# First experts: gates spread two experts ahead, the norm of the next group started earlier, other places for the late work

## The diff under test

The gates of expert e + 2 are spread right behind the mix of expert e (before: those of e + 1 ahead of it). The pre statistics of group g + 2 are taken at expert 6 of group g and aggregated at 7 (before: at expert 0 of group g + 1); turn, logits, gate steps, cut and rows move one expert forward. The post statistics are taken in two halves at experts 1 and 2, the post turn moves from expert 4 to 5, and `b` and `wh` go behind the mix. Group 1's pre norm uses bank 3 in place of 7. On GpSimd the skip addition goes behind the gate exponential. In the last stage the bias turn, copy and product go two experts later.

```diff
@@ -180,10 +180,18 @@

+        def norm_part_stats(dve, ch, i, g, mine, *ready):
+            held(dve, (ch.aggregated, GROUP * i), *ready)
+            for u in mine:
+                dve.bn_stats(ch.stats[:, u, :], x[:, GROUP * g + u, :]).then_inc(ch.stats_done, 1)
+
+
         def norm_stats(dve, ch, i, g, *ready, tiles=GROUP):
-            held(dve, (ch.aggregated, GROUP * i), *ready)
-            for u in range(tiles):
-                dve.bn_stats(ch.stats[:, u, :], x[:, GROUP * g + u, :]).then_inc(ch.stats_done, 1)
+            norm_part_stats(dve, ch, i, g, range(tiles), *ready)
+            norm_aggregate(dve, ch, i, tiles)
+
+
+        def norm_aggregate(dve, ch, i, tiles=GROUP):
             held(dve, (ch.stats_done, GROUP * i + tiles),
                  (ch.centred, GROUP * i - ch.elsewhere), (ch.var_done, i))
             for u in range(tiles):
@@ -1014,6 +1022,7 @@
             values_pe(pe, A, pairs - 1, 1, 3, 4)
             hidden_pe(pe, 0, 0, 3)
             spread_pe(pe, 0, 0)
+            spread_pe(pe, 0, 1)
             turn_back_pe(pe, A, pairs - 1, 1)

@@ -1108,11 +1117,16 @@
         AHEAD = 2
         W_A_AT = 5
         LAST = GROUPS - 1
-        PRE_AT = {"stats": 0, "turn": 2, "hi": 2, "lo": 2, "gates": 3, "rows": 7}
+        PRE_AT = {"stats": 6, "turn": 1, "hi": 1, "lo": 1, "gates": 2, "steps": 2, "cut": 5, "rows": 6}
         OUT_AT = 0
-        POST_AT = {"stats": 1, "turn": 4, "hi": 4, "lo": 4, "a": 5, "b": 6, "wh": 7}
-        POST_AT_LAST = {"stats": 1, "turn": 4, "hi": 4, "lo": 4, "b": 5, "wh": 6}
+        ALL_TILES, FRONT_TILES, REST_TILES = range(GROUP), range(GROUP // 2), range(GROUP // 2, GROUP)
+        POST_AT = {"stats": {1: FRONT_TILES, 2: REST_TILES}, "turn": 5, "hi": 5, "lo": 5, "a": 6, "b": 6, "wh": 7}
+        POST_AT_LAST = {"stats": {1: ALL_TILES}, "turn": 4, "hi": 4, "lo": 4, "b": 5, "wh": 6}
         SCORES_AT = {(2, 1): 0, (LAST, 2): 1, (LAST, 6): 2}
+
+
+        def pre_bank(g):
+            return FIRST_BANK if g == 1 else PRE_BANK

         def begun(g, e):
@@ -1126,11 +1140,13 @@
         def experts_pe(pe, g):
             for e in range(EXPERTS + 1):
                 if g < LAST and e == PRE_AT["turn"]:
-                    norm_turn(pe, pre, g + 1, PRE_BANK, (at[0].s["normed"], TILES))
+                    held(pe, (rows_copied, g + 1))
+                    norm_turn(pe, pre, g + 1, pre_bank(g + 1),
+                              *(((at[0].s["normed"], TILES),) if pre_bank(g + 1) == PRE_BANK else ()))
                 if g < LAST and e == PRE_AT["gates"]:
-                    gates_pe(pe, 0, g + 1, g + 1, PRE_BANK)
+                    gates_pe(pe, 0, g + 1, g + 1, pre_bank(g + 1))
                 if g < LAST and e == PRE_AT["rows"]:
-                    terms_turn_pe(pe, g + 1, PRE_BANK)
+                    terms_turn_pe(pe, g + 1, pre_bank(g + 1))
                 if g == 0 and e == W_A_AT:
                     w_a_pe(pe)
                 if g == 0 and e == EXPERTS - 1:
@@ -1141,12 +1157,16 @@
                     hidden_pe(pe, g, g, e + AHEAD)
                 elif g < LAST and EXPERTS <= e + AHEAD < EXPERTS + AHEAD:
                     hidden_pe(pe, g + 1, g + 1, e + AHEAD - EXPERTS)
-                if e + 1 < EXPERTS:
-                    spread_pe(pe, g, e + 1)
-                elif e + 1 == EXPERTS and g < LAST:
-                    spread_pe(pe, g + 1, 0)
                 if e < EXPERTS:
                     mix_pe(pe, g, e)
+                if e + 2 < EXPERTS:
+                    spread_pe(pe, g, e + 2)
+                elif g < LAST and e < EXPERTS:
+                    spread_pe(pe, g + 1, e + 2 - EXPERTS)
+                if g > 0 and e == post_at(g)["b"]:
+                    b_pe(pe, g - 1)
+                if g > 0 and e == post_at(g)["wh"]:
+                    wh_pe(pe, g - 1)
                 if e == OUT_AT and g > 0:
                     moe_turn_pe(pe, g - 1)
 
@@ -1160,18 +1180,14 @@
                 post_turn_pe(pe, j)
             if j == 0 and e == when["a"]:
                 a_pe(pe)
-            if e == when["b"]:
-                b_pe(pe, j)
-            if e == when["wh"]:
-                wh_pe(pe, j)

         def experts_act(act, g):
             for e in range(EXPERTS + 1):
                 if g < LAST and e == PRE_AT["hi"]:
-                    norm_hi(act, pre, g + 1, g + 1, PRE_BANK)
+                    norm_hi(act, pre, g + 1, g + 1, pre_bank(g + 1))
                 if g < LAST and e == PRE_AT["rows"]:
-                    rows_act(act, g + 1, PRE_BANK)
+                    rows_act(act, g + 1, pre_bank(g + 1))
                 if g > 0 and e == OUT_AT:
                     moe_copy_act(act, g - 1)
                 if g == 0 and e == LATE_ELU_AT:
@@ -1190,6 +1206,10 @@
                     fire_act(act, g, e + AHEAD)
                 elif g < LAST and EXPERTS <= e + AHEAD < EXPERTS + AHEAD:
                     fire_act(act, g + 1, e + AHEAD - EXPERTS)
+                if g > 0 and e == post_at(g)["b"]:
+                    b_act(act, g - 1)
+                if g > 0 and e == post_at(g)["wh"]:
+                    wh_act(act, g - 1)
 
         LATE_ELU_AT = 1
         LATE_PAIRS = (TILES // PAIR - 2, TILES // PAIR - 1)
@@ -1200,39 +1220,35 @@
                 norm_hi(act, post, GROUPS + j, j, POST_BANK)
             if j == 0 and e == when["a"]:
                 a_act(act)
-            if e == when["b"]:
-                b_act(act, j)
-            if e == when["wh"]:
-                wh_act(act, j)
-
-
-        def post_stats_dve(dve, j):
-            norm_stats(dve, post, GROUPS + j, j, (out_added, j + 1))
+
+
+        def post_stats_dve(dve, j, mine):
+            norm_part_stats(dve, post, GROUPS + j, j, mine, (out_added, j + 1))
+            if mine.stop == GROUP:
+                norm_aggregate(dve, post, GROUPS + j)

         def post_dve(dve, j, e, when):
-            if e == when["stats"]:
-                post_stats_dve(dve, j)
+            if e in when["stats"]:
+                post_stats_dve(dve, j, when["stats"][e])
             if e == when["lo"]:
                 norm_lo(dve, post, GROUPS + j, j, POST_BANK)

         def experts_dve(dve, g):
-            steps_at = {3: range(0, 6), 4: range(6, 12), 5: range(12, GATE_STEPS)}
+            steps_at = {PRE_AT["steps"] + k: range(6 * k, 6 * k + 6) for k in range(GATE_STEPS // 6)}
             for e in range(EXPERTS + 1):
                 if e < EXPERTS:
                     weigh_dve(dve, g, e)
                 if g > 0 and e == OUT_AT + 1:
                     out_dve(dve, g - 1)
                 if g < LAST:
-                    if e == PRE_AT["stats"] and g > 0:
-                        norm_stats(dve, pre, g + 1, g + 1, (at[0].s["x_done"], PAIR * (g + 2)))
                     if e == PRE_AT["lo"]:
-                        norm_lo(dve, pre, g + 1, g + 1, PRE_BANK)
+                        norm_lo(dve, pre, g + 1, g + 1, pre_bank(g + 1))
                     for k in steps_at.get(e, ()):
-                        gate_dve(dve, 0, g + 1, g + 1, PRE_BANK, k)
-                    if e == 6:
+                        gate_dve(dve, 0, g + 1, g + 1, pre_bank(g + 1), k)
+                    if e == PRE_AT["cut"]:
                         gate_cut_dve(dve, g + 1)
                 if g == 1 and e in (1, 3):
                     half = slice((e // 2) * EXPERTS * D, (e // 2 + 1) * EXPERTS * D)
@@ -1248,6 +1264,10 @@
                     w_arow_dve(dve)
                 if g == 0 and e == W_A_AT + 2:
                     split_dve(dve, early_splits[ROUTED:], ROUTED)
+                if g + 2 <= LAST and e == PRE_AT["stats"]:
+                    norm_part_stats(dve, pre, g + 2, g + 2, range(GROUP), (at[0].s["x_done"], PAIR * (g + 3)))
+                if g + 2 <= LAST and e == PRE_AT["stats"] + 1:
+                    norm_aggregate(dve, pre, g + 2)
                 if g > 0:
                     post_dve(dve, g - 1, e, post_at(g))
                 if (g, e) in SCORES_AT:
@@ -1621,13 +1641,14 @@
                     norm_neg_gp(gp, pre, g + 1, g + 1)
                     norm_rstd(gp, pre, g + 1)
                     norm_centre_gp(gp, pre, g + 1, g + 1, g + 1)
-                    skip_gp(gp, g + 1, g + 1)
                 if g > 0:
                     norm_neg_gp(gp, post, GROUPS + g - 1, g - 1)
                     norm_rstd(gp, post, GROUPS + g - 1)
                     norm_centre_gp(gp, post, GROUPS + g - 1, g - 1, g - 1)
                 if g < LAST:
                     gate_exp_gp(gp, g + 1)
+                if 0 < g < LAST:
+                    skip_gp(gp, g + 1, g + 1)
             last_rstd_gp(gp)
             norm_neg_gp(gp, post, GROUPS + LAST, LAST)
             last_centre_gp(gp)
@@ -1670,7 +1691,7 @@
             norm_hi(act, pre, I1, 0, PRE_BANK, tiles=OWN)
             for e in range(EXPERTS):
                 own_fire_act(act, e)
-                if e == 2:
+                if e == 5:
                     bias2_act(act, OWN_BIAS_BANK, OWN)

```

(6 more changed lines are left out.)

## The program it belongs to

```python
x = x + gnn0(layernorm(x), adj)      # masked attention over 2048 nodes, then ELU
x = x + ffn0(layernorm(x))           # 8 experts, top 2, GELU; the block returns tokens + experts
x = x + gnn1(layernorm(x), adj)      # graph attention with e = Wh1 + Wh2.T, then ELU
x = x + ffn1(layernorm(x))           # 8 experts, top 2, ReLU

def _moe(tokens, router_w, w1, b1, w2, b2):          # ffn0
    probs = softmax(tokens @ router_w.T)
    rw, re = top_k(probs, 2)
    combine = zeros((N, E)).at[arange(N)[:, None], re].set(rw / rw.sum(-1, keepdims=True))
    out = tokens
    for e in range(E):
        out = out + combine[:, e:e + 1] * (gelu(tokens @ w1[e] + b1[e]) @ w2[e] + b2[e])
    return out
```

## Where the time went without the edit

| what | value |
|---|---|
| median of three runs | 262.42 us (262.4 to 264.08) |
| the profiled execution | 262.39 us, span 260.6 us (cores 259.5 to 260.6) |
| busy share of the span | TensorE 90%, VectorE 76%, ScalarE 59%, GpSimd 47% |
| TensorE busy, 160 to 220 us in stretches of 10 us | 8.56, 8.33, 9.74, 7.85, 10.00, 9.46 us |
| granted TensorE clock, all stretches | 1.00 |
| weighing L822, mean of one | 679 ns |
| mix L833, two matmuls, mean of one | 606 ns |

### Its profile

The page is one execution under the profiler, slowest core; times in us unless marked ns, Lnnn a source line. Parts: engine busy times, 40 slices in busy tenths (PEclk is TensorE's granted clock), DMA queues, the critical chain, the costliest instruction groups (busy, mean ns, idle before and its releaser), DMA issues. The chain is left out here.

```text
span 260.6 us, 4866 instructions; the slowest of 8 cores (259.5 to 260.6 us)
## 1 busy us (share of the span) xinstructions
PE 234.2 (90%) x1579; PEld 160.1 (61%) x1579; DVE 198.2 (76%) x620; ACT 154.0 (59%) x265; POOL 123.1 (47%) x168
## 2 busy tenths in 40 slices
PE   1899789999999998999989979869979999899795
PEld 1656547787777775877767534334533534696595
DVE  1988999889989999998867368886598376746543
ACT  1456676667686885757676665635634736763451
POOL 2799999776566897562011501591391050210100
PEclk9999999999999999999999999999999999999999
DMA  6974675364444413930000000000000000000000
GB/s 166 268 241 165 241 209 161 148 239 163 161 163 161 161 52 128 317 153 1 3 0 3 1 0 0 3 0 0 1 4 0 1 0 3 1 3 0 0 3 20
DMA packets 6798, 21.78 MB, mean 84 GB/s; under 512 B 1491, under 2 KB 4214, under 8 KB 4470
## 3 DMA queue, kind: packets, MB, share of 16 engines
q1 hardware_dynamic: 6624, 21.28, 24.5%
q10 hardware_dynamic: 150, 0.20, 0.4%
HBM read 21.35 MB, written 0.13 MB: 82 GB/s over the span
## 5 line engine op out<-in xcount | busy, mean ns | idle before, releaser
L453 POOL TENSOR_SCALAR mask_slot<-slotA 128x256 bf16<-128x256 int32 x56 | 65.1, 1162 | 22.2 <-DVE mx L499 19.1
L540 ACT ACTIVATE pT<-bank 128x512 f16<-128x512 f32 x64 | 38.1, 598 | 30.6 <-PE bank L522 30.3
L562 PE MATMUL bank<-pT,v 128*128 128x256 f16 x384 | 51.4, 273 | 0.0
L535 DVE TENSOR_TENSOR pT<-bank,pT 128x512 f16<-128x512 f32 x64 | 42.9, 685 | 9.0 <-ACT pT L540 8.0
L478 PE MATMUL bank<-xT,tT 128*128 128x512 f16 x192 | 44.1, 379 | 0.5 <-DVE tT L391 0.5
L522 PE MATMUL bank<-ident,z 128*128 128x128 f32 x256 | 38.4, 274 | 4.8 <-DVE pT L535 4.0
L562 PEld LDWEIGHTS bank<-pT,v 128*128 128x128 f16 x384 | 37.5, 98 | 3.8
L833 PE MATMUL bank<-hid_ring,w2a 128*128 128x512 f32 x64 | 33.6, 606 | 3.5 <-DVE hid_ring L822 3.3
L522 PEld LDWEIGHTS bank<-ident,z 128*128 128x128 f32 x256 | 29.7, 140 | 10.8 <-issue 6.0
L499 DVE CUSTOM_DVE_ANT_0 z<-bank,mask_slot 128x512 f32<-128x512 f32 x56 | 35.2, 684 | 0.6
L808 ACT ACTIVATE hid_ring<-bank,b1a 128x512 f32<-128x512 f32 x32 | 21.9, 689 | 18.0 <-PE bank L801 17.4
(11 more groups left out here) (220 smaller groups left out, 377.7 us busy)
## 6 DMA issues: line engine op xcount, KB each, us to landing
slotA<-in_adj SPq DMA_DIRECT2D x16, 1024.0 KB, 6.3
x<-in_x SPq DMA_DIRECT2D x4, 256.0 KB, 5.3
w1b_raw<-in_w1b SPq DMA_DIRECT2D x1, 1024.0 KB, 10.1
w2b<-in_w2b SPq DMA_DIRECT2D x1, 1024.0 KB, 12.1
raw<-in_w1a SPq DMA_DIRECT2D x1, 512.0 KB, 7.4
w2a<-in_w2a SPq DMA_DIRECT2D x1, 512.0 KB, 7.2
raw<-in_wqkv ACTq DMA_DIRECT2D x1, 192.0 KB, 4.6
out<-x SPq DMA_DIRECT2D x1, 128.0 KB, 1.9
```

Source lines behind the costliest of these rows:

```text
L453: return eng.tensor_scalar(mask_of(n)[:, cols], adj_slot[:, n % ADJ_RING, cols], 0.0, MASKED, ALU.is_le, ALU.mult)
L535: eng.tensor_tensor(pT16[:, u // 2, keys, 1, rows], src, pT16[:, u // 2, keys, 0, rows], ALU.subtract).then_inc(A.s[f"spilled{q % 2}"], 1)
L540: eng.activation(pT16[:, u // 2, keys, 0, rows], src, ACT.Copy).then_inc(A.s["spilled_hi"], 1)
L562: mm = pe.matmul(bank[6 + w][:, 0:PAIR * P], v16[:, j, s, :], pT16[:, w, j, t, :], start=j == 0 and n == 0, stop=j == TILES - 1 and n == 2)
```

## Forecast, written ahead of the run

TensorE was taken to bound the stage of the first experts; 9.5 us of new waits less 4.5 us saved gave + 5 us on the kernel before, forecast 267.4 us, range 263.5 to 270.5.

## Timing with the edit

Slower: a run takes 5.2% more time than it did.

| | before | after |
|---|---|---|
| median of 6 runs, us | 262.41 | 276.38 (275.97 to 276.61) |
| ratio to before, 95% interval | | 1.0521 (1.0501 to 1.0542) |
| span of the slowest core, us | 260.6 | 274.6 |
| granted TensorE clock, mean of a core | 0.993 to 1.000 | 0.969 to 0.981 |
| TensorE busy share | 90% | 87% |

The change is 5.2% slower.

The account below looks back on a forecast made before the run.

Parts of the forecast that it names:

- The wait itself: Expert 3, groups 1 and 2: VectorE stands about 4 us awaiting the gate exponential; each group loses about 4 to 5 us net.
- The post chain: GpSimd's post norm work ahead of the gate exponential: taken at 4.64 us, its length in the kernel before.
- The step that failed: Stage of the first experts: TensorE's blocks follow without a gap between waits, so time comes or goes only as TensorE waits.
- 9.5 us of new waits: Groups 1 and 2 together: the loss from VectorE standing in expert 3, about 4 to 5 us net in each.
- The savings: TensorE waits removed at the group 1 and 2 turns, tail bias turn, post norm and some weighings: about 4 to 5 us.
- the 1.08 us at the turn: Turn of group 1: TensorE no longer waits for the late ELU, saving 1.08 us.
- The moved bias turn: Tail: the bias turn no longer waits for the gates, saving 0.40 us.
- The gates two ahead: Spreading gates two experts ahead doesn't help VectorE while it stands at another wait, in order; no size given.

## Looking back

### Why the direction was right and the size wrong

The forecast was 267.4 us (263.5 to 270.5), slower; the kernel took 276.38 us against 262.41 us before.

**Main cause.** After the change GpSimd computes the exponential of the next group's gates behind a post norm that starts one expert later, while VectorE asks for it one expert sooner. VectorE stood 3.34 and 3.46 us in groups 1 and 2, TensorE 5.09 and 4.07 us ahead of the mix of expert 4. With the exponential alone put ahead of the post norm the kernel took 269.15 us in place of 276.38 us. The loss has two halves: with matmuls put into the idle time, and the wait kept, it took 270.98 us. Groups 1 and 2 together lost 12.7 us, 6.9 by waiting and 5.8 because TensorE then ran for about 6 us at a granted clock near 0.5 each time. The long wait takes both moves: with the post statistics taken early again the kernel took 269.3 us (one execution), and VectorE's waits were 1.47 and 0.80 us; with the gate steps one expert later it took 271.56 us, with waits of 0.80 us.

**The wait itself: right, its size in part by luck.** It was forecast that VectorE would stand about 4 us in expert 3 of groups 1 and 2, and that TensorE would lose 4 to 5 us in each. VectorE stood 3.34 and 3.46 us, TensorE 5.09 and 4.07 us. Two errors within cancel. The post chain was taken at 4.64 us, its length before; it took 3.5 us, as its centring took 1.74 us and not 2.85 us. In the kernel before, the two centrings that ran beside a weight split of VectorE took 2.70 and 2.85 us, the others 1.74 us; after the change none runs beside one. And step 10, which otherwise takes 0.17 to 0.19 us, took 1.15 us in both groups, where the skip addition of GpSimd now ran at the same time.

**The step that failed: the clock was left out.** The forecast held that time comes or goes in this stage only as TensorE waits, so its sum, 9.5 us of new waits less 4.5 us saved, had only waits in it. A wait of TensorE of this length was priced at its own length; it cost its length and about 60% more: 5.8 us of slow matmuls on 9.2 us of idle time. Of the 9.0 us by which the forecast was exceeded these 5.8 us are the largest part; about 1.7 us are savings that did not come and 1.7 us a cost not seen (both below). In the stage of the first experts the kernel before shows full clock throughout, but also no idle time over 1.67 us, so its trace gave the lower clock no price. The Trainium skill says in "TensorE: Matmul & The Clock Gate", section "What's actually happening", that "the default state is throttled, and activity releases the throttle"; the trace agrees, with 0.52 granted behind 5.09 us of idle time, and 0.998 to 1.000 on all cores once the idle time was filled.

**The savings were oversized.** About 4.5 us of old waits were to go. In group 0 the 1.08 us at the turn went, but the group gained only 0.1 us: TensorE's waits for VectorE, 0.71 and 0.25 us for the weighing before, are 1.42 and 0.39 us for the weighing and 0.34 us for the turned norm after the change. In groups 1 and 2 TensorE's idle time was 3.1 and 2.4 us before; beside the new wait 1.5 us stayed in each, now at the mixes of experts 2 and 3, where VectorE works off norm, statistics, split and scores ahead of the weighing. The moved bias turn gave at most 0.2 us.

**A cost not seen.** `b` and `wh` of the last group stand behind the mix. The scores and the exponentials of the graph attention hang on `b`, so the last group and the stretch behind it grew by 1.7 us; with `b` and `wh` put back ahead of the mix, they shrank by 1.5 us on a core and the kernel by 1.1 to 1.8 us.

**The gates two ahead** could not help at the long wait, as VectorE takes the weighing in order, behind step 10. VectorE's waits for spread gates did fall, from 6.9 to 3.1 us between 160 and 215 us (a window that holds less of the loop after the change), but TensorE's two waits for the weighing there before the change (1.30 and 0.63 us) stood behind VectorE's own work and not behind the gates. What this part is worth alone was not tried.

**What stays with the exponential put first**, 269.15 us against 262.94 us before, is in part the lower clock again: cores of that run at full clock had spans of 263.4 to 264.6 us, the slowest 267.3 us. By these spans 2.7 to 3.9 of the 6.2 us are the clock; that is an estimate, as no run took the low clock out of this kernel.

### What to carry to other kernels

Where a producer and its consumer are moved in the same change, count the work between them on both engines, and look at what stands ahead of the producer in its own queue: here VectorE's distance from the statistics to the reader of the exponential shrank from 6.8 to 1.3 us, with 4.5 us of GpSimd's work in between. Price a wait of TensorE of several us with the slow matmuls behind it, look at every core, as the kernel's time is that of the slowest, and judge it by the granted clock per stretch, not by the busy share, which moved only from 90 to 87%. If the wait can't be removed, work put into it can give back what the clock costs, here 5.4 us.

### What the runs showed of the hardware that I had not expected

- The granted clock falls to its lower level within a stage and comes back: behind idle times of 4.07 and 5.09 us (the changed kernel) and 3.30 us (post statistics taken early again) it was 0.51 to 0.52 for about 6 us on the slowest core, with a pair of mix matmuls at 1.87 us in place of 0.97 us. With the exponential put ahead of the post norm, two idle times of 1.5 and 1.1 us with about 1.3 us of work between them were followed by the lower clock on the slowest core (0.56 for 3.6 us) and by full clock on another, in the same run. The length of the idle time alone does not decide: with the post statistics taken early again, 3.30 us left one core at 1.00, and 1.73 us were followed by 0.57 for 3.4 us on the slowest, while the kernel before had 1.67 us and stayed at 1.00. What sets one core apart from another is open.
- A VectorE operation on 128x4 elements took 1.15 or 1.16 us in place of 0.17 to 0.19 us whenever GpSimd's addition of 128x512 f32 (1.26 us) ran beside it, and ended with it: in groups 1 and 2 of the changed kernel and of the four variants that keep the addition right behind the exponential, and in none without that overlap. Not every operation is held so: in the kernel before, a weighing of 128x512 at 169.80 us took 0.65 us with the same addition (169.94 to 171.21 us) beside it. The Trainium skill names the sharing in "GPSIMD Engine Reference", section "8. Key points": GpSimd shares its memory interfaces with VectorE and contends with VectorE operations in a two-port mode or with two inputs from SBUF. The durations agree with contention; whether this one-input operation used two ports no run here shows.
